# Self-attention softmax with the maximum subtracted by VectorE, one exponential per score bank, and the division moved behind the values

## The chip, the cores and the metric

The kernel runs on one Trainium2 chip, on all eight cores at once. The batch is split over the cores, which exchange nothing: each takes 4 of the 32 sequences of 64 tokens (256 rows of 512 numbers) and reads its own copy of all weights. The metric is the device time of the slowest core in microseconds (us); lower is better. PE is TensorE, DVE is VectorE, ACT is ScalarE, POOL is GpSimd, and SP issues the DMAs.

## The reference

Six blocks follow one another, each added to the running activations `x` after a layer norm: cross-attention, self-attention, feed-forward, cross-attention, self-attention, feed-forward. The change touches the two self-attentions alone. The first one computes

```python
def _L0_attn_ref(x, Wq, bq, Wk, bk, Wv, bv, Wo, bo):
    B, L, D, H = (32, 64, 512, 32)
    HD = D // H
    ...
    scores = jnp.einsum('bhqd,bhkd->bhqk', q, k) / math.sqrt(hd)
    causal = jnp.tril(jnp.ones((l, l), bool))
    scores = jnp.where(causal, scores, -jnp.inf)
    att = jax.nn.softmax(scores, axis=-1)
    out = jnp.einsum('bhqk,bhkd->bhqd', att, v)
    ...
    return out @ Wo.T + bo
```

The second has 8 key and value heads for its 32 query heads, a rotary embedding on queries and keys, and no biases. Everything is float32 in and out.

## The kernel before

**Precision.** Large products run in bfloat16 with every operand split into a high part (rounded to bfloat16) and a low part (what is left); a product is three passes, high by high, high by low and low by high. So almost every result that feeds another product leaves its PSUM bank twice: ACT writes the high part, and then DVE writes the low part as bank minus high part. Weights arrive by DMA as float32 in chunks; each chunk is split in four pieces, the high part by DVE (`tensor_copy`, L968) and the low part by POOL (`tensor_tensor`, L816).

**Order.** Each engine runs its instructions in the order in which they stand, and semaphores alone hold it. That order comes from one list of jobs. For the self-attentions and feed-forwards the list is written out by hand in the strings `FIRST` and `SECOND`; every token is one job, such as `as/3` (scores of bank 3), and `ev` is the place at which ACT and DVE take the oldest product that still waits in its bank. The pieces of the weight split are put between the jobs by `place_chunks` from a running sum of estimated PE times per job (`PE_TIME`), so the number and kind of jobs ahead of a place shift the pieces. Two PSUM banks (`proj`) serve all the projections in turn: PE may fill one only when what it held two fills ago has been taken.

**Self-attention, per layer.** A core has two tiles `t` of 128 rows (two sequences of 64 tokens each, `b` counts the sequences 0 to 3). The 32 heads make four score banks per tile, so there are eight bank jobs `A` per layer, 16 in the program. For one bank of 128 partitions x 512 numbers (8 groups of 64 keys), the steps are:

- `as`: PE writes the causal mask by a matmul with the identity (L1316) and adds 24 small products (L1322).
- `am`: DVE takes the negated maximum of each group (`tensor_reduce`, L1095).
- `ax`: ACT runs eight exponentials of 64 columns (L927), each with its group's maximum as bias and with an accumulated row sum, from PSUM into `sc`, a ring of `SLOTS` = 4 buffers.
- `an`: DVE inverts the eight sums (`reciprocal`, L1100) and multiplies the 512 probabilities by them (`tensor_tensor`, L1102), both operands in SBUF.
- `at`: PE turns the probabilities by four transposes (L1341), ACT takes the high part (L935) and DVE the low part (L1105).
- `ap`, one per sequence: once the four banks of the tile are turned, PE multiplies values by probabilities in 48 small matmuls of 64 columns with 32 output rows (L1352); ACT and DVE take high and low part of the 128 x 256 result into `satt` (L861, L1002).
- `ao`: PE multiplies by the output weight (12 matmuls), DVE adds to `x` (L1041).

The values are `sv` (DVE adds a bias at L1085 in the first layer, ACT L919 and DVE L1088 split it into `vx`), the queries and keys `sq` and `sk` (ACT L884, L888, L894; DVE L1045, L1052). In `FIRST` the products `vc/0` and `vc/1`, which the next cross-attention needs, stand among the bank jobs. `warm` jobs are matmuls whose result nobody reads. In the feed-forward, the job `down` needs all pieces of the chunks `down0` and `down1` from its first matmul on. The last feed-forward scales its activations by `z`, `zs` and `quant`, and multiplies in `y1`.

## Time and profile before

| what | value |
|---|---|
| time, median of 3 runs | 525.99 us (525.75 to 526.24) |
| span of the profiled execution, slowest core (core 3) | 525.0 us |
| spans of the eight cores | 519.1 to 525.0 us |
| PE busy | 412.8 us (79%) |
| DVE busy | 353.2 us (67%) |
| ACT busy | 228.1 us (43%) |
| POOL busy | 213.5 us (41%) |
| first self-attention, first score bank to the last `ao` | 153.2 to 218.0 us |
| second self-attention, first score bank to the last `ao` | 461.2 to 508.5 us |

The page divides the span into 40 slices. The first self-attention lies in slices 12 to 17, the second in 36 to 39. In both, PE is less busy than its mean while DVE is busier. Stamps below are microseconds from the start of the span, on core 3.

### The profile page before, as it was taken

What the parts mean: (1) busy time and instruction counts of PE and PEld (TensorE: products, weight loads), DVE (VectorE), ACT (ScalarE), POOL (GpSimd) and SP (SyncE); (2) the same over time, 40 slices, a digit from 0 to 9 for tenths busy, and PEclk for the clock granted to TensorE, in tenths of its full rate; (3) what the DMA queues carried; (4) which work ended last, traced back from release to release, by engine and by line L of the source; (5) the groups of instructions that cost most, each with busy time, mean ns of one, the idle gap of its engine ahead of it and who ended that gap; (6) DMA issues with size and microseconds to landing.
All of it is one profiled execution on the core that took longest, in us unless ns stands there. A gap on an engine that the chain in (4) does not pass through costs nothing.

```text
span 525.0 us, 11334 instructions; the slowest of 8 cores (519.1 to 525.0 us)
## 1 busy us (share of the span) xinstructions
PE 412.8 (79%) x3590; PEld 279.5 (53%) x3590; DVE 353.2 (67%) x776; ACT 228.1 (43%) x774; POOL 213.5 (41%) x194
## 2 busy tenths in 40 slices
PE   1767876968688937779789987898998997887672
PEld 1354655745476523565357665676775654655330
DVE  3454768787836775466757677698788676658863
ACT  2564745543046483131222564444453441259612
POOL 3244454354833231453427341364455241300941
PEclk9998879999878956899889999899999998977596
DMA  7582262224302122222223232044123210000001
GB/s 220 136 239 65 64 197 69 94 87 154 105 40 81 41 82 80 82 82 82 80 79 100 104 122 82 2 162 154 66 104 99 104 64 18 1 1 2 1 2 40
DMA packets 7705, 44.49 MB, mean 85 GB/s; under 512 B 992, under 2 KB 1120, under 8 KB 3424
## 3 DMA queue, kind: packets, MB, share of 16 engines
q1 hardware_dynamic: 7648, 43.77, 25.4%
q8 instruction: 31, 0.51, 0.4%
q14 instruction: 26, 0.21, 0.1%
HBM read 43.24 MB, written 0.52 MB: 83 GB/s over the span
## 4 chain that ended last, share of the span: by engine, by line
PE 42%; DVE 23%; issue 14%; ACT 14%; DMA 2%; POOL 2%; DVEq 1%; ACTq 0%; SPq 0%; POOLq 0%
PE banks L1184 36%; DVE ring L968 3%; ACT area L861 3%; DVE small L1009 2%; ACT area L868 2%; ACT area L927 2%; PE banks L1260 2%; DVE area L1002 2%; DMA stage<-w_wk 2%; DVE area L1027 2%; ACT area L873 1%; DVE area L1102 1%; PE banks L1341 1%; DVE small L981 1%; DVE small L1095 1%
## 5 line engine op out<-in xcount | busy, mean ns | idle before, releaser
L816 POOL TENSOR_TENSOR ring<-stage,ring 128x512 bf16<-128x512 f32 (+4 forms) x152 | 169.0, 1122 | 235.2 <-DVE ring L968 214.8
L1184 PE MATMUL banks<-xT,ring 128*128 128x256 bf16 (+1 forms) x1116 | 105.5, 254 | 15.1 <-DVE xT L1002 4.4
L1184 PEld LDWEIGHTS banks<-xT,ring 128*128 128x128 bf16 x1116 | 89.8, 102 | 27.6 <-issue 20.2
L1184 PE MATMUL banks<-ring,area 128*128 128x512 bf16 (+1 forms) x336 | 83.9, 399 | 3.1 <-DVE area L1002 2.8
L868 ACT ACTIVATE area<-banks,small 128x192 f32<-128x192 f32 x96 | 39.5, 417 | 88.5 <-DVE small L1009 88.5
L968 DVE CAST ring<-stage 128x512 bf16<-128x512 f32 (+4 forms) x132 | 72.7, 564 | 0.2
L1184 PEld LDWEIGHTS banks<-ring,area 128*128 128x128 bf16 (+1 forms) x336 | 33.7, 102 | 40.5 <-issue 11.7
L1002 DVE TENSOR_TENSOR area<-banks,area 128x256 bf16<-128x256 f32 (+4 forms) x76 | 33.6, 443 | 27.0 <-ACT area L861 26.7
L861 ACT ACTIVATE area<-banks 128x256 bf16<-128x256 f32 (+5 forms) x88 | 36.1, 411 | 33.6 <-PE banks L1184 25.9
L927 ACT ACTIVATE area<-banks,small 128x64 f32<-128x64 f32 x128 | 38.2, 337 | 9.3 <-DVE small L1095 9.3
L1027 DVE TENSOR_TENSOR area<-banks,area 128x512 bf16<-128x512 f32 x48 | 32.9, 685 | 6.1 <-ACT area L873 6.1
L1260 PE MATMUL banks<-consts_sb,normed 128*128 128x128 f32 x192 | 30.0, 278 | 8.7 <-DVE normed L1023 8.5
L1032 DVE TENSOR_TENSOR area<-banks,area 128x256 bf16<-128x256 f32 (+1 forms) x48 | 20.2, 420 | 20.3 <-ACT area L877 19.6
L1184 PE MATMUL banks<-area 96*128 96x192 bf16 (+1 forms) x192 | 25.1, 269 | 10.2 <-DVE area L1002 5.0
L873 ACT ACTIVATE area<-banks 128x512 bf16<-128x512 f32 x48 | 28.6, 596 | 6.7 <-PE banks L1260 5.8
L877 ACT ACTIVATE area<-banks 128x256 bf16<-128x256 f32 (+1 forms) x48 | 18.4, 383 | 27.1 <-PE banks L1184 26.5
L1260 PEld LDWEIGHTS banks<-consts_sb,normed 128*128 128x128 f32 x192 | 21.8, 143 | 15.0 <-issue 14.5
L927 ACT ACTIVATION_READ_ACCUMULATOR area<-banks,small 128x1 f32 x128 | 29.4, 230 | 0.0
L1184 PEld LDWEIGHTS banks<-area 96*128 96x128 bf16 (+1 forms) x192 | 19.3, 114 | 16.0 <-issue 14.3
L1022 DVE TENSOR_TENSOR normed<-area,small 128x256 f32<-128x256 f32 x48 | 21.8, 454 | 8.2 <-DVE small L1015 8.0
L1009 DVE TENSOR_REDUCE small<-banks 128x2 f32<-128x384 f32 x48 | 26.3, 548 | 1.3 <-PE banks L1184 1.3
L1341 PE MATMUL banks<-consts_sb,area 128*128 128x128 f32 x64 | 14.2, 362 | 15.1 <-DVE area L1102 14.5
(145 smaller groups left out, 626.4 us busy)
## 6 DMA issues: line engine op xcount, KB each, us to landing
stage<-w_wq SPq DMA_DIRECT2D x8, 1024.0 KB, 5.0
stage<-w_wo SPq DMA_DIRECT2D x8, 1024.0 KB, 4.9
stage<-w_wq SPq DMA_DIRECT2D x4, 768.0 KB, 8.8
stage<-w_wo SPq DMA_DIRECT2D x4, 768.0 KB, 5.3
stage<-w_a_wq SPq DMA_DIRECT2D x2, 1024.0 KB, 5.1
stage<-w_a_wo SPq DMA_DIRECT2D x2, 1024.0 KB, 4.8
stage<-w_up SPq DMA_DIRECT2D x2, 1024.0 KB, 5.1
stage<-w_down SPq DMA_DIRECT2D x2, 1024.0 KB, 4.9
```

The source lines that it names most:

```text
L816: pool.tensor_tensor(split(j.c, LO, j.cols), staged(j.c, j.cols), split(j.c, HI, j.cols), ALU.subtract).then_inc(sm["lo_pool"], 1)
L861: ins = act.activation(dst, src, ACT.Copy, scale=j.c.scale if k in ("kc", "kl") else 1.0)
L868: ins = act.activation(probs[:, j.U % 2, i, :], score[j.U % 2][:, i * KEYS:(i + 1) * KEYS], ACT.Exp, bias=negmax[j.U % 2][:, i:i + 1], acc ...
L873: act.activation(pT[:, j.U % 2, HI, :], turn, ACT.Copy).then_inc(sm["t_hi"], 1)
L927: ins = act.activation(sc[:, j.A % SLOTS, i], group_scores(j)[:, i], ACT.Exp, bias=smax[:, j.A % SLOTS, i:i + 1], accum_out=ssum[:, j.A % ...
L968: dve.tensor_copy(split(j.c, HI, j.cols), staged(j.c, j.cols)).then_inc(sm["hi_dve"], 1)
L1002: ins = dve.tensor_tensor(lo, src, hi, ALU.subtract)
L1009: dve.tensor_reduce(negmax[j.U % 2], score[j.U % 2][:, 0:2 * KEYS].rearrange("p (i k) -> p i k", i=2), AX.X, ALU.max, negate=True).then_in ...
L1022: dve.tensor_tensor(main, probs[:, j.U % 2, :, 0:S], rinv[j.U % 2].unsqueeze(2).to_broadcast([P, 2, S]), ALU.mult)
L1027: dve.tensor_tensor(pT[:, j.U % 2, LO, :], turn, pT[:, j.U % 2, HI, :], ALU.subtract).then_inc(sm["t_free"], 1)
L1184: mm = pe.matmul(ps, stat(s), mov(m), start=first and n == 0, stop=last and n == 2, skip_group_check=True)
L1260: mm = pe.transpose(turn[:, n * P:(n + 1) * P], normed[:, j.U % 2, n * P:(n + 1) * P], identf)
```

## The change

For each bank, DVE still takes the maxima, but then itself adds the negated maxima to the 512 scores, from PSUM into `sc` (new L1102). ACT runs one exponential over all 512 columns, in place in SBUF, without bias and without row sums (new L930). The step `an` is gone: the probabilities are turned undivided. The sums come from PE: `ap` gets eight more matmuls of 256 columns (new L1372), whose stationary operand `slot_ones` is a block of ones, and which write into the second half of the same bank the row sum of each attended value, in the same place. `ap` is now taken by DVE alone: a `reciprocal` over 128 x 256 sums (new L1111), and a product of attended value and inverse into float32 `whole32` (new L1113). A new job `aq` splits that into `satt`: high part by ACT, low part by DVE (new L1116). PE may overwrite a score bank once DVE has subtracted, where before it waited for ACT's exponentials. `ao` waits for the low parts. The `warm/2` ahead of the banks in `SECOND` is gone, and both strings are written anew around the bank jobs: on ACT, the exponential of bank 2 (`ax/2`) now stands ahead of the copies of `sk/1` (the `ev` behind it), and every `am` of DVE is followed at once by its subtraction.

```diff
+C_MASK, C_PERM, C_COS, C_SIN, C_EVEN, C_IDENT, C_SLOT, C_END = 0, 64, 192, 256, 320, 322, 450, 482
...
-xt1/0 ev xn1/1 sq/0 sk/0 ev ev xt1/1 ev as/0 sq/1 am/0 ax/0 as/1 ev am/1 ax/1 sk/1 as/2 as/3 an/0 am/2 an/1 ev at/0 ax/2 sv/0 am/3 ev an/2 at/1 as/4
+xt1/0 ev xn1/1 sq/0 sk/0 ev ev xt1/1 ev as/0 sq/1 am/0 ax/0 as/1 ev am/1 ax/1 sk/1 as/2 as/3 am/2 ax/2 ev at/0 am/3 ax/3 at/1 sv/0 as/4 at/2
...
+        slot_ones = consts[:, C_SLOT:C_END].bitcast(BF16)[:, 1:4 * HD:2]
...
                 elif k == "ax":
-                    act.wait_ge(sm["as_max"], j.A + 1)
...
-                    for i in range(GROUPS // 2):
-                        ins = act.activation(sc[:, j.A % SLOTS, i], group_scores(j)[:, i], ACT.Exp,
-                                             bias=smax[:, j.A % SLOTS, i:i + 1], accum_out=ssum[:, j.A % SLOTS, i:i + 1])
-                    ins.then_inc(sm["as_exp"], 1)
+                    act.wait_ge(sm["as_sub"], j.A + 1)
+                    at = sc[:, j.A % SLOTS].rearrange("p g k -> p (g k)")
+                    act.activation(at, at, ACT.Exp).then_inc(sm["as_exp"], 1)
+                elif k == "aq":
+                    act.wait_ge(sm["proj_free"], attended[j.a, j.b])
+                    act.activation(attended_part(j, HI), attended32(j)[0].rearrange("p (k t) -> p k t", k=KC), ACT.Copy).then_inc(sm["att_hi"], 1)
...
                 elif k == "am":
...
+                    dve.tensor_reduce(smax[:, at], group_scores(j), AX.X, ALU.max, negate=True).then_inc(sm["as_max"], 1)
                     if j.A >= SLOTS:
 
-                        dve.wait_ge(sm["as_exp"], j.A - SLOTS + 1)
...
+                        dve.wait_ge(sm["at_full"], j.A - SLOTS + 1)
+                    dve.wait_ge(sm["as_max"], j.A + 1)
+                    dve.tensor_tensor(sc[:, at], group_scores(j), smax[:, at].unsqueeze(2).to_broadcast([P, GROUPS // 2, L]), ALU.add).then_inc(sm["as_sub"], 1)
+                elif k == "ap":
+                    dve.wait_ge(sm["proj_full"], j.F + 1)
...
+                    dve.reciprocal(inverse, ps[:, KC * L:2 * KC * L]).then_inc(sm["att_r"], 1)
+                    dve.wait_ge(sm["att_r"], done + 1)
+                    dve.tensor_tensor(whole32, ps[:, 0:KC * L], inverse, ALU.mult).then_inc(sm["proj_free"], 1)
+                elif k == "aq":
+                    dve.wait_ge(sm["att_hi"], GB * j.a + j.b + 1)
+                    dve.tensor_tensor(attended_part(j, LO), attended32(j)[0].rearrange("p (k t) -> p k t", k=KC), attended_part(j, HI),
+                                      ALU.subtract).then_inc(sm["att_lo"], 1)
...
+                    for part in (HI, LO):
+                        for r in range(KC):
+                            mm = pe.matmul(ps[32 * r:32 * r + 32, KC * L:2 * KC * L], slot_ones,
+                                           spT[:, j.b % 2, part, r].rearrange("p x t -> p (x t)"), start=part == HI, stop=part == LO, skip_group_check=True)
...
-                    pe.wait_ge(sm["proj_free"], ready[1 if j.a == 0 else 4, "att", j.t])
+                    pe.wait_ge(sm["att_lo"], GB * j.a + 2 * j.t + 2)
```

On DVE in the first self-attention, from the maximum of bank 6 to the low part of sequence 1, now (L1097 maximum, L1102 subtraction, L1120 low part of a turned bank, L1111 and L1113 the division, L1116 low part of `aq`, L972 a weight piece):

```order
L1097 TENSOR_REDUCE small<-banks 128x8
L1102 TENSOR_TENSOR area<-banks,small 128x512
L1120 TENSOR_TENSOR area<-banks,area 128x2x256
L1111 RECIPROCAL area<-banks 128x256
L1113 TENSOR_TENSOR area<-banks,area 128x256
L972 CAST ring<-stage 128x512
L1097 TENSOR_REDUCE small<-banks 128x8
L1102 TENSOR_TENSOR area<-banks,small 128x512
L1116 TENSOR_TENSOR area<-area 128x4x64
L1111 RECIPROCAL area<-banks 128x256
L1113 TENSOR_TENSOR area<-banks,area 128x256
```

And the same stretch of DVE before, from the maximum of bank 7 on:

```order
L1095 TENSOR_REDUCE small<-banks 128x8
L968 CAST ring<-stage 128x512
L1105 TENSOR_TENSOR area<-banks,area 128x2x256
L1002 TENSOR_TENSOR area<-banks,area 128x4x64
L1105 TENSOR_TENSOR area<-banks,area 128x2x256
L1100 RECIPROCAL small<-small 128x8
L1102 TENSOR_TENSOR area<-area,small 128x512
```

The one low part of an attended result (L1002) has become a reciprocal, a product and a low part, and the normalization of whole banks is gone.

On DVE in the first feed-forward, around the last product ahead of `down/0` (the `e` of tile 1, whose low part is the second L1002; L1108 squares, L1111 splits the hidden values), before:

```order
L968 CAST ring<-stage 128x512
L1108 TENSOR_TENSOR k1T<-k1T 128x512
L1002 TENSOR_TENSOR vl<-banks,vl 128x2x128
L968 CAST ring<-stage 128x512
L1111 TENSOR_TENSOR k1T<-k1T 128x4x128
```

The same place now:

```order
L972 CAST ring<-stage 128x512
L1123 TENSOR_TENSOR k1T<-k1T 128x512
L1006 TENSOR_TENSOR vl<-banks,vl 128x2x128
L972 CAST ring<-stage 128x512 x2
L1126 TENSOR_TENSOR k1T<-k1T 128x4x128
```

The weight pieces stand one place later: the last piece of `down1`, which lay two casts ahead of L1108 before, is now the first of the two behind L1006.

On DVE near the end of the program, from the low part of the last attended result on, before (L1147 to L1152 are `z`, L1158 to L1163 are `zs`, L1166 is `quant`, L1041 the second `ao`):

```order
L1147 TENSOR_TENSOR small<-small 128x1
L1148 TENSOR_SCALAR k1T<-X,small 128x512
L1150 TENSOR_SCALAR small<-small 128x1
L1152 TENSOR_REDUCE small<-k1T 128x1
L1002 TENSOR_TENSOR area<-banks,area 128x4x64
L1158 TENSOR_SCALAR small<-small 128x1
L1160 RECIPROCAL small<-small 128x1
L1161 TENSOR_SCALAR small<-small 128x1
L1163 TENSOR_SCALAR small<-small 128x1
L1166 TENSOR_SCALAR v<-k1T 128x512
L1041 TENSOR_TENSOR X<-banks,X 128x512
```

The same place now, where L1045 is the second `ao`:

```order
L1162 TENSOR_TENSOR small<-small 128x1
L1163 TENSOR_SCALAR k1T<-X,small 128x512
L1165 TENSOR_SCALAR small<-small 128x1
L1167 TENSOR_REDUCE small<-k1T 128x1
L1045 TENSOR_TENSOR X<-banks,X 128x512
L1173 TENSOR_SCALAR small<-small 128x1
L1175 RECIPROCAL small<-small 128x1
L1176 TENSOR_SCALAR small<-small 128x1
L1178 TENSOR_SCALAR small<-small 128x1
L1181 TENSOR_SCALAR v<-k1T 128x512
```

The scaling and rounding of tile 0 stood ahead of the second `ao` on DVE and stand behind it now.

## Rows read from the trace of the kernel before

**Rows 1.** Page, costliest groups: line, engine, operation, shapes, count | busy us, mean ns | idle before, releaser.

```profile
L927 ACT ACTIVATE area<-banks,small 128x64 f32<-128x64 f32 x128 | 38.2, 337 | 9.3 <-DVE small L1095 9.3
...
L873 ACT ACTIVATE area<-banks 128x512 bf16<-128x512 f32 x48 | 28.6, 596 | 6.7 <-PE banks L1260 5.8
...
L1341 PE MATMUL banks<-consts_sb,area 128*128 128x128 f32 x64 | 14.2, 362 | 15.1 <-DVE area L1102 14.5
```

**Rows 2.** Windows: stretch, length, busy us (count) of PE, PEld, DVE, ACT, POOL, clock, DMA.

```profile
190.00:202.00 12.00, 5.14 (x109) 3.65 (x110) 9.44 (x18) 7.91 (x43) 4.07 (x4) 0.50 0.31 97
```

**Rows 3.** Timeline of PE, first self-attention: start, us, what, [idle before, releaser].

```profile
158.80 0.38 PE L1316 MATMUL banks<-maskb,consts_sb 128*128 128x512 bf16 x1
...
190.44 0.83 PE L1352 MATMUL banks<-area,vx 128*32 128x64 bf16 x48 [5.95 <-DVE area L1105]
...
201.67 4.87 PE L1184 MATMUL banks<-ring,area 128*128 128x512 bf16 x12 [1.32 <-DVE area L1002]
...
214.31 3.69 PE L1184 MATMUL banks<-ring,area 128*128 128x512 bf16 x12 [0.21 <-DVE area L1002]
```

**Rows 4.** Single lines of DVE: count: ns min/median/max, first and last start, shapes.

```profile
L1102 DVE TENSOR_TENSOR area<-area,small x16: 692/722/3492, 165.9 to 494.3; 128x512 f32<-128x512 f32 x16
L1105 DVE TENSOR_TENSOR area<-banks,area x16: 674/684/693, 169.8 to 497.7; 128x512 bf16<-128x512 f32 x16
```

**Rows 5.** Single lines of DVE, small operands: reciprocals of 2 and 8 columns, and an 8-column maximum.

```profile
L1015 DVE RECIPROCAL small<-small x48: 148/154/171, 52.0 to 436.3; 128x2 f32<-128x2 f32 x48
L1100 DVE RECIPROCAL small<-small x16: 184/193/204, 165.6 to 494.0; 128x8 f32<-128x8 f32 x16
L1115 DVE MAX8 small<-small x2: 165/168/170, 229.1 to 245.2; 128x8 f32<-128x8 f32 x2
```

**Rows 6.** Lines by shape, 130 to 240 us, DVE: 256 columns out of PSUM.

```profile
L1002 DVE TENSOR_TENSOR area<-banks,area 128x256 bf16<-128x256 f32 x4 | 1.7, 416 | 1.0 <-ACT area L861 1.0
```

**Rows 7.** Timeline of ACT: two copies of 512 columns from SBUF.

```profile
160.29 1.33 ACT L888 ACTIVATE area<-area,consts_sb 128x512 bf16<-128x512 f32 x2
```

**Rows 8.** Timeline of DVE, first self-attention.

```profile
163.06 0.68 DVE L1095 TENSOR_REDUCE small<-banks 128x8 f32<-128x512 f32 x1
163.66 2.04 DVE L968 CAST ring<-stage 128x512 bf16<-128x512 f32 x3
...
168.75 1.11 DVE L1052 SCALAR_TENSOR_TENSOR area<-banks,bqk_sb,area 128x128 bf16<-128x128 f32 x4
...
175.17 1.72 DVE L1088 TENSOR_TENSOR vx<-area,vx 64x256 bf16<-64x256 f32 x4 [1.94 <-ACT vx L919]
```

**Rows 9.** Timeline of DVE, first feed-forward: the cast behind the last low part.

```profile
240.52 0.42 DVE L968 CAST ring<-stage 128x512 bf16<-128x512 f32 x1
```

**Rows 10.** Timeline of POOL: the low part of that cast, and six in a row later.

```profile
241.08 1.15 POOL L816 TENSOR_TENSOR ring<-stage,ring 128x512 bf16<-128x512 f32 x1 [1.64 <-DVE ring L968]
...
277.43 7.51 POOL L816 TENSOR_TENSOR ring<-stage,ring 128x512 bf16<-128x512 f32 x6 [1.46 <-DVE ring L968]
```

**Rows 11.** Timeline of PE: `down/0`, and the queries of the second cross-attention.

```profile
239.23 5.34 PE L1184 MATMUL banks<-ring,k1T 128*128 128x512 bf16 x24
...
277.24 10.04 PE L1184 MATMUL banks<-xT,ring 128*128 128x256 bf16 x84 [0.59 <-DVE k1T L1000]
```

**Rows 12.** Timeline of DVE, second self-attention and what follows.

```profile
462.84 0.69 DVE L1095 TENSOR_REDUCE small<-banks 128x8 f32<-128x512 f32 x1 [1.85 <-PE banks L1322]
...
490.28 3.49 DVE L1102 TENSOR_TENSOR area<-area,small 128x512 f32<-128x512 f32 x1
...
508.55 0.69 DVE L1041 TENSOR_TENSOR X<-banks,X 128x512 f32<-128x512 f32 x1 [0.85 <-PE banks L1184]
...
509.49 0.68 DVE L981 BATCH_NORM_STATS2 small<-X 128x6 f32<-128x512 f32 x1
```

**Rows 13.** Timeline of PE, second self-attention: the two `ao`.

```profile
496.64 4.19 PE L1184 MATMUL banks<-ring,area 128*128 128x512 bf16 x12
...
505.69 2.75 PE L1184 MATMUL banks<-ring,area 128*128 128x512 bf16 x12 [1.26 <-DVE area L1002]
```

More of the change, by code:

```diff
@@ L293 @@
 stat4/0 | o/2.3.1 o/2.4.1 | o/2.5.1 o/2.6.1 xn4/0 | o/2.7.1 xt4/0 | o/3.0.1 o/3.1.1 o/3.2.1 o/3.3.1 ev o/3.4.1 o/3.5.1 o/3.6.1 o/3.7.1 add4/1 stat4/1
-xn4/1 sk/0 sq/0 ev ev rk/0 xt4/1 ev rq/0 ev sk/1 ev ev mk/0 sq/1 mq/0 as/0 am/0 as/1 ev ax/0 warm/2 am/1 rk/1 ax/1 rq/1 as/2 ev as/3 ev an/0 mk/1 am/2
-mq/1 an/1 ax/2 am/3 sv/0 at/0 an/2 as/4 ev ax/3 as/5 at/1 sv/1 am/4 an/3 ev at/2 ax/4 as/6 am/5 an/4 at/3 ax/5 am/6 wround as/7 ax/6 wsum ev an/5 am/7
-ap/0 ap/1 at/4 an/6 ev an/7 at/5 ax/7 ev at/6 at/7 ao/0 ev stat5/0 ap/2 ap/3 ev warm/0 warm/1 ao/1 z/0 ev zs/0 quant/0 qt/0 ev ev y1/0 stat5/1 ev z/1
+xn4/1 sk/0 sq/0 ev ev rk/0 xt4/1 ev rq/0 ev sk/1 ev ev mk/0 sq/1 mq/0 as/0 am/0 ax/0 as/1 ev am/1 ax/1 rk/1 rq/1 as/2 ev ev am/2 ax/2 mk/1 as/3
+mq/1 at/0 am/3 ax/3 sv/0 at/1 as/4 ev sv/1 at/2 am/4 ax/4 as/5 ev at/3 am/5 ax/5 wsum ev wround as/6 am/6 ax/6 ap/0 as/7 ap/1 am/7 ax/7 at/4 ev
+at/5 aq/0 ev at/6 aq/1 ao/0 at/7 ev ap/2 ap/3 stat5/0 ev ev warm/0 aq/2 aq/3 warm/1 ao/1 z/0 ev zs/0 quant/0 qt/0 ev ev y1/0 stat5/1 ev z/1
 gelu/0 zs/1 warm/0 quant/1 warm/1 warm/2 qt/1 ev y1/1 ev gelu/1
@@ L333, in plan_step @@
         p.put("warm", h=i, A=max((j.A + 1 for j in p.jobs if j.kind == "as" and j.h == i), default=0))
-    elif name in ("as", "am", "ax", "an", "at"):
+    elif name == "aq":
+        p.put("aq", a=a, b=i)
+    elif name in ("as", "am", "ax", "at"):
         p.put(name, a=a, t=i // KC, h=i % KC, A=first + i)
     elif name == "ap":
-        p.later("ap", made=(s, "att", i // 2), a=a, b=i, A=first + KC * (i // 2) + KC - 1)
+        p.later("ap", hi=False, a=a, b=i, A=first + KC * (i // 2) + KC - 1)
     elif name == "ao":
@@ L664, in fill_views @@
                 return [(ps.rearrange("p (k t) -> p k t", k=KC), xT[:, part, :, j.t * P:(j.t + 1) * P])]
-            if j.kind == "ap":
-                return [(ps[:, 0:KC * L].rearrange("p (k t) -> p k t", k=KC), satt[:, part, :, j.b * L:(j.b + 1) * L])]
             dst = fT if j.kind == "f" else eT
             return [(ps[:, 0:2 * P].rearrange("p (k t) -> p k t", k=2), dst[:, part, :, j.t * P:(j.t + 1) * P])]
-        PLAIN = ("kc", "kl", "vc", "vl", "q", "xt", "ap", "f", "e")
+        PLAIN = ("kc", "kl", "vc", "vl", "q", "xt", "f", "e")
         def self_values(j, part):
@@ L710, in turned_probs, with attended32, attended_part @@
             return spT[:, :, part, j.h].rearrange("p b x t -> p b (x t)")
+        def attended32(j):
+            return att32[:, j.b % 2, 0:KC * L], att32[:, j.b % 2, KC * L:2 * KC * L]
+        def attended_part(j, part):
+            return satt[:, part, :, j.b * L:(j.b + 1) * L]
         def turned_bank(j):
```

41 lines of the change are left out of this document (18 added, 23 removed).

## The prediction

> **What bounds the kernel now.** I read the windows of the two self-attentions first, then the timelines of PE and DVE there, then the single lines. PE waits in them: ahead of the transposes L1341 it sat idle for 15.1 us, 14.5 us of it for the normalization on DVE [rows 1]. In the stretch 190 to 202 us PE is busy for 5.14 of 12 us at half clock (0.50, that is 1.2 GHz), while DVE is busy for 9.44 us and ACT for 7.91 us [rows 2]. So neither self-attention is bound by PE's work: the chain goes maximum, exponentials, normalization, transposes, high part, low part, and DVE has two or three stations of it in one queue. The reader is to see in [rows 3] that PE waits 5.95 us for a low part of DVE before the first attended values, and 1.32 us for the last low part ahead of the first `ao`, which begins at 201.67 us, the second at 214.31 us. In the second layer they begin at 496.64 and at 505.69 us [rows 13].
>
> **What the change removes.** Per bank ACT does eight exponentials with their sum reads, issued about 0.29 us apart by the mean of 0.34 us and its overlap [rows 1], some 2.4 us. One pass over 512 columns from SBUF costs about 0.66 us, half of the pair in [rows 7]. That is 1.7 us less per bank, 27 us of ACT's time in 16 banks. DVE loses the small reciprocal (0.19 us, 0.29 with its wait) and the product with two SBUF operands, 0.69 us at least but up to 3.49 us [rows 4, 12]. That stretch appears only here, not where one operand is in PSUM: L1105 never exceeds 0.69 us [rows 4]. The Trainium skill (GPSIMD Engine Reference, Specifications) says that POOL and VectorE share interfaces to SBUF and contend on VectorE instructions with two SBUF inputs; the rows agree.
>
> **What it adds on DVE.** Per bank a subtraction out of PSUM, 0.69 us by L1105, issued 0.10 us behind the end of the maximum (0.68 us): the pair holds the queue for 1.4 us. Per sequence, eight in the program, the low part (0.42 us, [rows 6]) stays, and a product out of PSUM (0.42 us) and a reciprocal of 256 columns come on top. No row shows a wide reciprocal. Bound below: an ordinary pass over 256 columns, 0.42 us [rows 6]. Bound above: from 2 to 8 columns the reciprocal grows from 0.154 to 0.193 us [rows 5], 6.5 ns for each column, while an 8-column maximum needs only 0.168 us. Carried to 256 columns that is 0.15 + 254 x 0.0065 = 1.80 us. I take 1.80, as the two nearest rows are reciprocals and their spreads (148 to 171, 184 to 204 ns) don't touch. With gaps one division holds DVE for 1.80 + 0.10 + 0.35 = 2.25 us.
>
> The Trainium skill (VectorE: DVE Perf Modes, Walkthrough: the 8-slice pipeline in each mode) says that the reciprocal is an iterative divide with a repeat count of 8. Read as eight cycles a column at the 0.96 GHz that the page gives, that gives an estimate of 2.3 us for one, 0.5 us above mine, and with eight in series some 4 us more in the whole sum.
>
> **What it adds on PE.** Eight matmuls of 256 columns per sequence. The 512 columns of L1316 take 0.38 us at full clock [rows 3], so one of 256 about 0.19 us; 48 matmuls with 32 output rows took 0.83 us together [rows 3], far less than one by one, so four run side by side. Bounds 0.35 us (two rounds) to 1.4 us (one by one); I take 0.35. PE has idle time there, so I count it only where `ap` leads to a waiting DVE, and inside the checkpoints below.
>
> **First self-attention, up to the first `ao`.** Up to the maximum of bank 1 at 163.06 us [rows 8] nothing moves, since PE and ACT are on `sq/1`. From there I add up DVE's queue in its new order. Work: seven pairs, 10.0; six low parts of turned banks, 0.61 each, 3.7; the low part of `sk`, 1.0 [rows 8]; two values, 0.6 + 1.72 each [rows 8], 4.7; weight pieces, 5.0 (three together took 2.0 beside POOL, [rows 8]); two divisions, 4.5; two low parts of `aq`, 0.75. Sum 29.7. Waits: behind each subtraction DVE needs ACT's exponential and then a copy of 0.6 us [rows 1] before its next low part can run, 0.1 + 0.66 + 0.5 + 0.1 = 1.4 us, and nothing of another bank stands between. This comes three times (banks 1, 3 and 4 of the turn), 4.2. For `sk` it is 2.0, as ACT must do `ax/2` and then four copies; for the values 1.8 twice, as before (1.94 in [rows 8]); for the high part of `aq/0`, 1.2. Sum 11.0. 163.06 + 29.7 + 11.0 = 203.8 us, plus 0.25 to PE: the first `ao` begins at 204.05 instead of 201.67, **+2.4**.
>
> **Up to the second `ao`.** The first takes 4.87 us at the low clock of then [rows 3], to 208.9. The transposes of bank 7 now stand behind it, with high and low part, to 211.0; DVE adds and takes statistics until 213.1, casts two pieces to 213.8, and divides twice to 218.4. The product `vc/1` may start only when the first division has freed its bank (216.1) and takes 2.8 us or more; its bank is free at 220.5, and the second `ao` starts at 220.8 instead of 214.31: **+6.5** in all for this layer. What the exponentials saved is spent: ACT is no longer late, DVE is.
>
> **The feed-forward behind it.** The job list got shorter ahead, and the weight pieces stand a place later. `down/0` starts at 239.23 us [rows 11], directly behind the last `e`, since its last piece was ready. Now that piece's cast takes the place of the one at 240.52 us [rows 9], whose POOL part runs from 241.08 to 242.23 [rows 10]. With 0.25 us to PE, `down/0` starts at 242.5: **+3.2**, on PE's own path, with no cover. By the same shift, the last piece of the weight chunk that the fifth query of the next cross-attention needs is POOL's fourth in the run of six from 277.43 us (1.25 us each, [rows 10]) instead of the third: ready at 282.4 instead of 281.2. The fifth query starts 3 x 1.43 us behind 277.24 [rows 11], 281.5: **+1.1**.
>
> **Second self-attention.** From the first maximum at 462.84 us [rows 12]: eight pairs 11.4, seven low parts 4.3, rotations and masks of tile 1 4.2, values 2.3, weight mean 0.4, two divisions 4.5, two low parts of `aq` 0.8. Those have two SBUF operands and run beside POOL's rounding of the last weight, where L1102 took 3.49 us instead of 0.69 [rows 12]: none to 2.8 us more, I take 1.2. Work 29.1. Waits: the masks behind `ax/2` 2.3, turned bank 1 1.3, values 0.4 and 1.9, bank 4 behind `ap/1` 1.5, the rotated queries 0.3, sum 7.7. That gives 499.6, and the first `ao` at 499.8 instead of 496.64: +3.2. It takes 4.2 us [rows 13] to 504.0; bank 7 to 506.0; add and statistics to 508.2; two divisions to 512.7; two low parts to 513.5; the second `ao` at 513.8 instead of 505.69: **+8.1**.
>
> **The end.** Before, only one copy stood between the second `ao`'s add (508.55) and the last statistics (509.49) [rows 12]. Now `zs`, `quant` and `qt` of tile 0 stand behind that add too: four small operations 0.8, ACT's rounding and DVE's 1.5, the turn and its copy 1.1, against the 0.3 of the copy: **+3.1**.
>
> **Sum.** 6.5 + 3.2 + 1.1 + 8.1 + 3.1 = 22.0 us. The profiled execution spans 525.0 us and lies 1.0 under the median of 525.99, which I keep: 548.0 us.
>
> **Rivals.**
> 1. *The reciprocal is an ordinary pass (0.42 us).* Each division is 1.4 us shorter. Four in series ahead of each second `ao`: 5.5 us less, twice, 537.0. For it: small operands show latency more than rate; against it: [rows 5]. The Trainium skill (VectorE: DVE Perf Modes, The TRN2 errata) gives (N+151)/0.96 ns for a float32 two-tensor pass; at N = 8 that is 166 ns, which the maximum's 168 ns agrees with and the reciprocal's 193 does not.
> 2. *Faster than before: ACT's relief reaches the end.* If the reciprocal is an ordinary pass and DVE's new waits of 1.4 us are covered (two thirds of the 11.0 + 7.7 us vanish, 12.5), 537.0 - 12.5 gives 524.5, and less where the two-operand stretches of L1102 (up to 2.8 us, [rows 12]) stood on the path too. I put 521. It decides when DVE's queue is shorter than before by more than the 7.4 us of the shifted pieces and of the end. For it: 27 us of ACT work are gone. Against it: the order puts nothing between exponential and low part.
> 3. *The waits are longer.* Ones matmuls one by one (1 us each on four `ap` that DVE waits for) and POOL's contention at its upper bound: +5.6, about 554 to 556.
>
> **How the numbers follow.** Forecast 0.72 (its own range 541 to 555), rival 1 0.13, rival 2 0.10 (of which 0.03 within 0.2% of before), rival 3 0.05. The range 534 to 556 takes in the forecast, rival 1 and most of rival 3, and leaves out rival 2 and the tails, under 2 in 10. A measurement of this kernel can tell about 0.2% from no change. Slower 0.90, same 0.03, faster 0.07.
>
> **What would show it.** The line of the reciprocal at 128 x 256: 1.8 us or 0.42 us settles the largest term. The first and second `ao` at about 204 and 221, at 500 and 514 in the second layer plus the 10.8 us by which that layer starts later; an idle time of about 3 us ahead of `down/0` with POOL's last piece as its end; `quant` of tile 0 behind the second add. ACT's busy time should fall to about 200 us, DVE's rise by some 5 to 10. The prediction fails if the wide reciprocal is fast, or if DVE sits idle far less than the 18.7 us of waits counted here.

## The result and the profile after

The changed kernel takes 553.16 us (median, 552.85 to 553.56), the kernel before in the same comparison 525.87 us: a ratio of 1.0517, with an interval of 1.0502 to 1.0532. It is slower, as forecast, and 5.2 us later than the 548.0 us predicted. The profiled execution spans 551.3 us on core 3. In some executions the cores of one die run at a lower granted clock and the program takes some per cent longer; all times, medians and differences below leave these out.

Head of the page of the changed kernel, and of its costliest groups the new exponential; L1199 is the product line that was L1184:

```profile
PE 422.6 (77%) x3650; PEld 283.8 (51%) x3650; DVE 361.9 (66%) x776; ACT 199.3 (36%) x534; POOL 212.6 (39%) x194
...
L930 ACT ACTIVATE area<-area 128x512 f32<-128x512 f32 x16 | 10.1, 630 | 49.8 <-DVE area L1102 49.8
```

ACT lost 28.8 us of work, DVE gained 8.7. The second row answers to the 128 small exponentials of [rows 1]: 10.1 us where they took 38.2, and ACT sits idle for 49.8 us ahead of them, until DVE has subtracted. The relief bought idle time.

Single lines on core 3 (count: ns min/median/max, first and last start): reciprocal, its product, low part of `aq`, subtraction:

```profile
L1111 DVE RECIPROCAL area<-banks x8: 1748/1750/1757, 194.4 to 523.2; 128x256 f32<-128x256 f32 x8
...
L1113 DVE TENSOR_TENSOR area<-banks,area x8: 424/425/425, 196.2 to 525.1; 128x256 f32<-128x256 f32 x8
...
L1116 DVE TENSOR_TENSOR area<-area x8: 415/422/2017, 199.5 to 526.1; 128x256 bf16<-128x256 f32 x8
...
L1102 DVE TENSOR_TENSOR area<-banks,small x16: 691/692/692, 154.9 to 501.7; 128x512 f32<-128x512 f32 x16
```

The reciprocal takes 1.75 us each of eight times: the estimate of 1.80 from the slope between 2 and 8 columns holds, and an ordinary pass (0.42) is refuted. The subtraction out of PSUM never stretches, where the product of two SBUF operands that it replaces reached 3.49 us [rows 4].

Windows of DVE's queue from the second maximum to the low part that releases the first `ao`, per layer (stretch, length, busy us and count of PE, PEld, DVE, ACT, POOL, clock, DMA). The changed kernel, second layer and first:

```profile
473.15:512.65 39.50, 23.75 (x345) 17.13 (x344) 28.61 (x47) 13.57 (x29) 12.99 (x3) 0.61 0.00 1
163.10:203.80 40.70, 26.27 (x301) 15.12 (x300) 28.61 (x52) 13.16 (x29) 12.18 (x12) 0.71 0.19 65
```

The same two stretches of the kernel before, second layer and first:

```profile
462.84:496.50 33.66, 24.19 (x337) 17.51 (x337) 27.23 (x51) 27.15 (x148) 9.77 (x3) 0.65 0.01 1
...
163.10:201.60 38.50, 22.79 (x309) 13.75 (x305) 30.28 (x60) 26.36 (x134) 13.96 (x12) 0.75 0.12 42
```

In the first layer DVE is busy for 28.61 us instead of 30.28, and yet the first `ao` is later: its idle time rose from 8.2 to 12.1 us. In the second layer its work rose by 1.4 us and its idle time from 6.4 to 10.9. Of the waits of DVE over the whole program (line waited for: us, times, longest) the one that grew most is that of a turned bank's low part for ACT's copy. The changed kernel first, then the kernel before:

```profile
DVE area L1120 <- ACT area L939: 14.7, 7, 5.7
```

```profile
DVE area L1105 <- ACT area L935: 5.1, 5, 2.0
```

Only 6.7 of the 14.7 us lie in the two windows: three times 1.31 us in the first layer, where the wait was 1.98 us in all before, and 1.31 and 1.49 us in the second. The other two, 2.29 and 5.71 us, are for bank 7 and stand behind each layer's first `ao`. The longer one, on DVE in the second layer, with the add that follows it:

```profile
518.36 0.69 DVE L1120 TENSOR_TENSOR area<-banks,area 128x512 bf16<-128x512 f32 x1 [5.71 <-ACT area L939]
518.97 0.68 DVE L1045 TENSOR_TENSOR X<-banks,X 128x512 f32<-128x512 f32 x1
```

Timeline of DVE, changed kernel, first layer (start, us, what, [idle before, releaser]): the wait for the copies of `sk/1`, one of the three waits of a turned bank, and the divisions ahead of the second `ao`:

```profile
168.99 1.13 DVE L1056 SCALAR_TENSOR_TENSOR area<-banks,bqk_sb,area 128x128 bf16<-128x128 f32 x4 [1.86 <-ACT area L900]
...
180.47 0.69 DVE L1102 TENSOR_TENSOR area<-banks,small 128x512 f32<-128x512 f32 x1
182.47 0.69 DVE L1120 TENSOR_TENSOR area<-banks,area 128x512 bf16<-128x512 f32 x1 [1.31 <-ACT area L939]
...
211.14 1.75 DVE L1111 RECIPROCAL area<-banks 128x256 f32<-128x256 f32 x1
212.99 0.42 DVE L1113 TENSOR_TENSOR area<-banks,area 128x256 f32<-128x256 f32 x1
213.34 1.75 DVE L1111 RECIPROCAL area<-banks 128x256 f32<-128x256 f32 x1
215.19 0.42 DVE L1113 TENSOR_TENSOR area<-banks,area 128x256 f32<-128x256 f32 x1
```

Timeline of PE, changed kernel: ones matmuls, the second `ao` of the first layer, `down/0`, and the two `ao` of the second layer, which answer to [rows 3, 11, 13]:

```profile
209.24 0.41 PE L1372 MATMUL banks<-area,consts_sb 128*32 128x256 bf16 x8
...
220.58 2.75 PE L1199 MATMUL banks<-ring,area 128*128 128x512 bf16 x12 [1.18 <-DVE v L1006]
...
247.97 5.34 PE L1199 MATMUL banks<-ring,k1T 128*128 128x512 bf16 x24 [3.24 <-POOL ring L822]
...
512.79 4.28 PE L1199 MATMUL banks<-ring,area 128*128 128x512 bf16 x12 [6.97 <-DVE area L1116]
...
526.68 4.17 PE L1199 MATMUL banks<-ring,area 128*128 128x512 bf16 x12 [4.04 <-DVE area L1116]
```

Since clock and arrangement differ a little from core to core, the comparison of kernels goes by legs: the mean over eight cores of the time between the same events of each profiled execution. `am1` is the stamp of the first maximum, ao0 and ao1 the adds of the first layer's two `ao`, down the start of `down/0`, s the first scores of the second cross-attention, am2 the first maximum of the second layer, ao3 and ao4 its adds.

```
kernel           am1  ->ao0  ->ao1 ->down   ->s   ->am2  ->ao3  ->ao4  ->end    sum
before        153.35  50.22  11.96  21.11  48.07  175.08  37.38   7.61  16.40  521.17
after         152.81  54.26  14.86  24.51  50.52  174.06  45.98  12.06  20.37  549.41
e1_copy       153.06  51.76  13.52  24.56  50.32  174.62  42.29   7.90  19.67  537.70
e2_pieces     153.72  54.26  14.88  21.11  49.44  173.81  46.03  12.09  20.36  545.70
e3_tail       153.58  54.46  14.92  24.52  50.29  174.34  46.01  12.08  16.31  546.51
e4_no_ones    153.60  54.30  14.89  24.52  51.07  174.10  46.17  12.08  20.31  551.05
e5_order      153.59  49.90  14.58  24.55  51.94  173.88  41.70  12.25  20.18  542.59
e7_all        153.81  49.93  14.29  21.12  48.67  174.94  42.74  12.04  16.19  533.73
e8_all_copy   152.54  48.10  13.12  21.11  47.88  174.39  37.18   8.55  16.41  519.29
e9_at7        153.55  48.20  14.01  21.11  49.01  174.18  39.66  12.55  16.10  528.38
e10_lnexp     153.68  47.98  10.63  21.11  49.39  174.17  34.58   8.10  16.56  516.20
e11_at7_copy  152.63  46.22  11.50  21.11  47.69  175.20  35.41   8.56  16.61  514.94
e12 (Ln alone)153.06  51.30  12.35  24.53  52.17  173.72  41.80   7.51  19.43  535.85
```

From before to after: -0.5 ahead of the first bank, +4.0 and +2.9 in the first layer, +3.4, +2.5, -1.0 between, +8.6 and +4.5 in the second, +4.0 at the end: 28.2 us.

### The profile page after: what moved, and what is told of

The parts are those of the page before. It is cut to its first block, busy times and chain, and to the rows that moved or that the text cites. A ratio compares the mean times of both kernels' runs of the same rounds, so it can differ in the third digit from the quotient of the medians.

```text
span 551.3 us, 11207 instructions; the slowest of 8 cores (548.2 to 551.3 us)
## 1 busy us (share of the span) xinstructions
PE 422.6 (77%) x3650; PEld 283.8 (51%) x3650; DVE 361.9 (66%) x776; ACT 199.3 (36%) x534; POOL 212.6 (39%) x194
## 4 chain that ended last, share of the span: by engine, by line
PE 40%; DVE 25%; issue 15%; ACT 14%; DMA 2%; POOL 2%; DVEq 1%; ACTq 0%; SPq 0%; POOLq 0%
PE banks L1199 34%; DVE ring L972 4%; ACT area L874 2%; DVE small L1013 2%; ACT area L867 2%; DVE area L1111 2%; PE banks L1275 2%; DMA stage<-w_wk 2%; DVE area L1006 2%; DVE area L1031 2%; ACT area L879 1%; DVE area L1102 1%; DVE small L1097 1%; POOL ring L822 1%; ACT vx L925 1%
## 5 line engine op out<-in xcount | busy, mean ns | idle before, releaser
L1199 PE MATMUL banks<-xT,ring 128*128 128x256 bf16 (+1 forms) x1116 | 108.4, 259 | 15.8 <-DVE xT L1006 4.4
L1199 PEld LDWEIGHTS banks<-xT,ring 128*128 128x128 bf16 x1116 | 91.3, 104 | 29.4 <-issue 20.6
L1199 PE MATMUL banks<-ring,area 128*128 128x512 bf16 (+1 forms) x336 | 84.5, 401 | 13.8 <-DVE area L1116 12.4
L972 DVE CAST ring<-stage 128x512 bf16<-128x512 f32 (+4 forms) x132 | 71.6, 558 | 0.3
L874 ACT ACTIVATE area<-banks,small 128x192 f32<-128x192 f32 x96 | 39.6, 417 | 88.0 <-DVE small L1013 88.0
L1199 PEld LDWEIGHTS banks<-ring,area 128*128 128x128 bf16 (+1 forms) x336 | 33.8, 102 | 51.7 <-issue 23.3
L1006 DVE TENSOR_TENSOR area<-banks,area 128x256 bf16<-128x256 f32 (+4 forms) x68 | 30.3, 445 | 25.0 <-ACT area L867 24.7
L867 ACT ACTIVATE area<-banks 128x256 bf16<-128x256 f32 (+5 forms) x80 | 32.9, 411 | 24.2 <-PE banks L1199 23.8
L1199 PE MATMUL banks<-area 96*128 96x192 bf16 (+1 forms) x192 | 24.7, 266 | 9.6 <-DVE area L1006 5.1
L930 ACT ACTIVATE area<-area 128x512 f32<-128x512 f32 x16 | 10.1, 630 | 49.8 <-DVE area L1102 49.8
L1199 PEld LDWEIGHTS banks<-area 96*128 96x128 bf16 (+1 forms) x192 | 19.0, 113 | 15.2 <-issue 13.9
L826 POOL TENSOR_TENSOR small<-small 128x1 f32<-128x1 f32 x12 | 7.4, 615 | 41.1 <-DVE small L989 41.0
L1199 PE MATMUL banks<-k1T,area 128*128 128x192 bf16 x192 | 21.0, 246 | 0.8 <-DVE area L1006 0.8
```

The source lines that it names most:

```text
L867: ins = act.activation(dst, src, ACT.Copy, scale=j.c.scale if k in ("kc", "kl") else 1.0)
L874: ins = act.activation(probs[:, j.U % 2, i, :], score[j.U % 2][:, i * KEYS:(i + 1) * KEYS], ACT.Exp, bias=negmax[j.U % 2][:, i:i + 1], acc ...
L972: dve.tensor_copy(split(j.c, HI, j.cols), staged(j.c, j.cols)).then_inc(sm["hi_dve"], 1)
L1006: ins = dve.tensor_tensor(lo, src, hi, ALU.subtract)
L1199: mm = pe.matmul(ps, stat(s), mov(m), start=first and n == 0, stop=last and n == 2, skip_group_check=True)
```

## The experiments

Ratios are to the kernel before of the same comparison; us less or more are to the changed kernel's 553.16 us, which was timed in another comparison, so a difference of one or two us between comparisons is not to be read. Of the long job strings only the parts that differ are shown. The theory: the loss has four parts, the division on DVE, DVE's waits behind its subtractions, the shifted weight pieces, and the longer tail.

### The division alone: e1_copy

```diff
-                    dve.reciprocal(inverse, ps[:, KC * L:2 * KC * L]).then_inc(sm["att_r"], 1)
+                    dve.tensor_copy(inverse, ps[:, KC * L:2 * KC * L]).then_inc(sm["att_r"], 1)
```

> The changed kernel (553.2 us) with a plain copy out of PSUM in place of the 128x256 reciprocal, so the attended values are multiplied by the row sums instead of divided by them: only the price of that one instruction changes, 1.75 us to about 0.42. Theory (the wide reciprocal stands in DVE's queue on the path, eight times in series): 1.33 us less each, 10.6 us less, 542.5 us, with the second output product 5.3 us earlier in each layer. Rival (the reciprocal is covered, the loss is in the order of the queue and in shifted pieces): less than 3 us of gain, 550 us or more.

542.55 us (542.19 to 543.05), ratio 1.031 (1.0285 to 1.0334): 10.6 us less. L1111 of this kernel:

```profile
L1111 DVE COPY area<-banks x8: 414/416/424, 192.8 to 512.0; 128x256 f32<-128x256 f32 x8
```

This kernel leaves the division out: the attended values are multiplied by the sums. Eight times 1.33 us is 10.7, so the work removed and the time gained agree in sum, but not leg by leg. Each leg holds two divisions, 2.7 us: the ->ao1 leg gave only 1.3, the ->ao4 leg 4.2. The expected 5.3 us per layer came as 3.8 in the first and 7.9 in the second, so the agreement in sum is in part luck. PE, e1_copy, its last `ao`:

```profile
514.13 2.75 PE L1199 MATMUL banks<-ring,area 128*128 128x512 bf16 x12 [1.38 <-DVE area L1116]
```

After 1.38 us of idle time the product takes 2.75 us, at a granted clock of 1.00; in the changed kernel, after 4.04 us, it took 4.17 at 0.66. There the wait was paid twice, 1.4 us on top.

### The weight pieces: e2_pieces

In `place_chunks` every piece from `down0` to `wq1_11` is attached one place earlier, those of `down0` and `down1` two.

```diff
+    for k in reversed(moved):
+        back = 2 if placed[k][2] in ("down0", "down1") else 1
+        placed[k][0] = max(placed[k - back][0], start[placed[k][2]])
```

> The changed kernel with the weight pieces from down0 to wq1_11 put back to the places among the jobs that they have in the kernel before; all else as changed. Theory (the shifted last piece of down1 holds up down/0 for 3.2 us, the shifted query piece another 1.1 to 1.4): 4.5 us less, 548.7 us, and no idle time ahead of down/0 that POOL ends. The late keys' product (7.96 us at low clock where it was 5.40) tells whether the stall also costs clock: if so, some 2 us more, 546.5 us. Rival (the stall is made good later, as the next attention has slack): 552 to 553 us.

549.65 us (549.5 to 549.84), ratio 1.0445 (1.0407 to 1.0482): 3.5 less, where 4.5 was expected. PE, e2_pieces (L1208 is the product line):

```profile
241.54 0.83 PE L1208 MATMUL banks<-vl,ring 128*128 128x128 bf16 x12
242.21 5.34 PE L1208 MATMUL banks<-ring,k1T 128*128 128x512 bf16 x24
```

The stall of 3.24 us is gone, and the ->down leg is 21.11 us as before. The ->s leg recovered only 1.1 of its 2.5 us. The 546.5 us that the expectation named for a stall that also costs clock did not come.

### The tail: e3_tail

```diff
-ao/1 z/0 ev zs/0 quant/0 qt/0 ev ev y1/0 stat5/1
+ao/1 z/0 zs/0 quant/0 qt/0 ev ev ev y1/0 stat5/1
```

> The changed kernel with zs, quant and qt of tile 0 ahead of the place where DVE takes the second output product of the last self-attention, as in the kernel before. Theory (3.1 us were lost there by the order of DVE's queue alone): 3.0 us less, 550.2 us. Rival (that work is covered by PE's product at low clock anyway): within 0.7 us of 553.2.

548.99 us (547.91 to 550.33), ratio 1.0433 (1.0403 to 1.0462): 4.2 less, 4.1 of it in the last leg, where I had costed 3.1. DVE, changed kernel: the add of the last `ao` and the statistics that follow it.

```profile
530.95 0.69 DVE L1045 TENSOR_TENSOR X<-banks,X 128x512 f32<-128x512 f32 x1 [3.10 <-PE banks L1199]
...
533.37 0.43 DVE L1181 TENSOR_SCALAR v<-k1T 128x512 bf16<-128x512 f32 x1 [1.01 <-ACT k1T L958]
534.63 0.42 DVE L1184 COPY v<-banks 128x512 bf16<-128x512 bf16 x1 [0.84 <-PE banks L1423]
534.97 0.68 DVE L985 BATCH_NORM_STATS2 small<-X 128x6 f32<-128x512 f32 x1
```

From the add to the statistics are 4.02 us here, 0.94 before [rows 12]. That is the 3.1 counted. The fourth microsecond stands right behind them. PE and DVE, changed kernel, the product `y1` of tile 0 and what takes it:

```profile
535.20 1.86 PE L1429 MATMUL banks<-ring,v 128*128 128x512 bf16 x4 [0.68 <-DVE v L1184]
```

```profile
537.17 0.75 DVE L1187 SCALAR_TENSOR_TENSOR v<-banks,small,rows_sb 128x512 f32<-128x512 f32 x1 [0.97 <-PE banks L1429]
```

The product takes 1.86 us, at a granted clock of 0.50, and DVE waits 0.97 us for it. Before the change and in e3_tail it takes 1.02 us, and before the change DVE does not wait.

### The ones matmuls: e4_no_ones

The eight matmuls L1372 are left out (the loop over `HI`, `LO` and `r` in `ap`), and with them the row sums.

> The changed kernel without the eight matmuls with ones per sequence: the reciprocal reads what the bank held before, so the row sums are left out. Theory (they run four side by side in 0.36 us at full clock, and PE has time there): at most 0.4 us on each of four waits, 551.5 to 553 us. Rival (PE's added work on the path is what made it slower): 3 us or more less, 550 us or below.

555.13 us (553.83 to 555.63), ratio 1.0544 (1.0517 to 1.0572). That is 2.0 us more, where 551.5 to 553 was expected, and the two intervals of the ratio overlap. No leg gets shorter by 0.1 us; ->s grows by 0.55 and the stretch ahead of the first bank, where nothing was edited, by 0.8. So no cost of the sums on PE shows: they took 0.41 us per sequence at full clock.

### The waits behind the subtractions: e5_order

ACT's copies of `sk/1` go ahead of `ax/2`, and where two turned banks or another bank's pair were at hand, they go between a subtraction and the low part that waits for its exponential.

```diff
-sk/1 as/2 as/3 am/2 ax/2 ev at/0 am/3 ax/3 at/1 sv/0 as/4 at/2
-ev am/4 ax/4 at/3 sv/1
+sk/1 as/2 as/3 am/2 ev ax/2 at/0 at/1 am/3 ax/3 sv/0 as/4 at/2
+ev at/3 am/4 ax/4 sv/1
...
-as/6 ap/1 am/6 ax/6 at/4 ev as/7 am/7 ax/7 aq/0 ev
+as/6 ap/1 at/4 am/6 ax/6 ev as/7 am/7 aq/0 ax/7 ev
...
-mq/0 as/0 am/0 ax/0 as/1 ev am/1
+mq/0 as/0 as/1 ev am/0 ax/0 am/1
...
-am/2 ax/2 mk/1 as/3 mq/1 at/0 am/3 ax/3 sv/0 at/1
+am/2 mk/1 as/3 mq/1 ax/2 at/0 at/1 am/3 ax/3 sv/0
```

> The changed kernel with jobs swapped around the banks only: in both layers the turned copy of an earlier bank stands ahead of the next bank's maximum, subtraction and exponential; sk/1 and the raw copy of sq/1 stand ahead of the exponentials that held them up; the high part of aq/0 stands ahead of the last exponential. Nothing is added or removed. Theory (DVE sat idle 1.3 us behind three subtractions and 1.9 us for sk in the first layer, and 1.3, 1.3, 1.0 and 0.9 us in the second, because of that order): 5 to 6 us up to the first output product of the first layer and 3 us in the second, in all 7 to 9 us less, 545 us. Rival (DVE's work sets the pace, a wait taken away here comes back at the next product of PE): under 2 us, 551.5 us or more.

545.05 us (544.91 to 545.55), ratio 1.0381 (1.0348 to 1.0414): 8.1 less, -4.4 in the ->ao0 leg (5 to 6 expected) and -4.3 in the ->ao3 leg (3 expected), with not one instruction removed. DVE, e5_order, the same low parts:

```profile
167.40 1.12 DVE L1056 SCALAR_TENSOR_TENSOR area<-banks,bqk_sb,area 128x128 bf16<-128x128 f32 x4
168.80 1.29 DVE L1120 TENSOR_TENSOR area<-banks,area 128x512 bf16<-128x512 f32 x2 [0.28 <-ACT area L939]
...
177.78 0.69 DVE L1120 TENSOR_TENSOR area<-banks,area 128x512 bf16<-128x512 f32 x1
```

The waits of 1.86 and 1.31 us are gone or down to 0.28. But ->s is longer by 1.4 us, which no edit in that leg explains; the clock there is taken up below.

### The parts together: e7_all and e8_all_copy

e7_all joins e2, e3 and e5; e8_all_copy adds the copy of e1.

> The changed kernel with weight pieces where they were before, the end of the program ordered as before, and the swaps of the bank jobs, all three together; the arithmetic is that of the changed kernel. Theory (the losses are separate and add up): 553.2 less 3.4 to 4.5, less 4.0, less what the swaps alone give (7 to 9), 537 us. Rival (they share the same waits): 542 us or more. Either way slower than the 526 us of before, as the eight wide reciprocals stay.

> As the kernel with all three reorderings, and with a copy in place of the wide reciprocal (values multiplied by the row sums, not divided): what the change would be with a division that costs an ordinary pass. Theory (the reciprocals are 10.7 us in series and everything else has been put right): 526 to 527 us, the time of before. Rival A (the wide exponential then shows its 27 us of relief of ACT): 520 us or less. Rival B (product and low part of aq and the later bank 7 still cost): 531 us or more.

e7_all: 536.09 us (535.68 to 537.06), ratio 1.0214 (1.019 to 1.0238). The three gave 3.5 + 4.2 + 8.1 = 15.8 us apart, 17.1 together, and with e1's 10.6 the four parts alone add up to 26.4 of the 27.3 us lost. e8_all_copy, which leaves the division out, takes 523.64 us (522.39 to 524.46), ratio 0.9962 (0.9944 to 0.9979), 12.4 us less than e7_all. So with order, pieces and tail mended, and a reciprocal at the price of an ordinary pass, nothing of the loss is left: this kernel is 0.4% faster than before. Neither the 526 to 527 us of the theory nor the rival's 520 or less came; the copy gave 1.7 us more than the work it removes.

### Bank 7 ahead of the first `ao`: e9_at7 and e11_at7_copy

```diff
-at/6 ao/0 ev at/7 ev stat2/0
+at/6 at/7 ao/0 ev ev stat2/0
...
-aq/1 ao/0 at/7 ev ap/2
+aq/1 at/7 ao/0 ev ap/2
```

e9_at7 is e7_all with this; e11_at7_copy has the copy of e1 as well.

> As the kernel with all three reorderings, with the true reciprocal, and the transposes of bank 7 ahead of the first output product in both layers, as before. Theory (bank 7's turn, high and low part behind that product hold up the last two attended products by 2.4 us a layer): 4 to 5 us less than the kernel with the three reorderings alone. Rival (DVE is busy with the division of sequence 1 there, so the low part of bank 7 only pushes the output product back): within 1 us of it.

> The same kernel with a copy on DVE in place of the reciprocal (values multiplied by the row sums, not divided): the bound for any division on DVE. Theory (eight times 1.33 us in series, as with the unordered kernel, whose loss by them was 10.6 us): 521.5 to 523 us. Rival (with bank 7 moved, part of the reciprocals is covered): 525 us or more.

e9_at7: 532.34 us (531.91 to 532.63), ratio 1.0139 (1.0118 to 1.0161), 3.75 less than e7_all, a little under the 4 to 5 expected, mostly in ->ao3 (-3.1) and ->ao0 (-1.7). e11_at7_copy: 521.21 us (518.4 to 522.67), ratio 0.9903 (0.9873 to 0.9933), which leaves the division out.

### The division on ACT: e10_lnexp and e12_lnexp_alone

The inverse is the exponential of the negated logarithm, both on ACT; DVE keeps the product. e10_lnexp does this in e9_at7, e12_lnexp_alone in the changed kernel as it is. Both compute everything.

```diff
+                elif k == "ap":
+                    act.wait_ge(sm["proj_full"], j.F + 1)
...
+                    act.activation(inverse, proj[j.F % 2][:, KC * L:2 * KC * L], ACT.Ln).then_inc(sm["att_l"], 1)
+                    act.wait_ge(sm["att_l"], done + 1)
+                    act.activation(inverse, inverse, ACT.Exp, scale=-1.0).then_inc(sm["att_r"], 1)
...
-                    dve.reciprocal(inverse, ps[:, KC * L:2 * KC * L]).then_inc(sm["att_r"], 1)
```

> The kernel with the three reorderings and bank 7 ahead of the output product (532.3 us), with the reciprocal moved from DVE to ACT: ACT takes the logarithm of the row sums out of PSUM and the exponential of its negative, two passes over 256 columns; DVE keeps the product. The result is the full computation. Theory (what remains of the loss is 1.75 us of DVE's queue, eight times, and ACT has the time): DVE gains 1.85 us each, the two passes cost 0.8 us of waiting on some of them, 8 to 11 us less, 521 to 524 us and so faster than the 525.9 us of before. Rival (each switch between logarithm and exponential loads a table, 1.28 us in the row of the final activation, up to 16 times): 532 us or more.

> The changed kernel in its own order, with one edit: the inverse of the row sums is made by ScalarE, as a logarithm out of the bank and an exponential with scale -1 (0.38 and 0.42 us for 256 columns in the run before), and VectorE keeps only the product. The full computation. Theory (the wide reciprocal holds VectorE's queue, 1.75 us a division, and the reordering is a gain of its own beside it): the two layers' first ao come about 2 us and 3 to 4 us earlier, the two divisions in series ahead of each second ao give 1 to 4 us each, together 9 to 13 us: 540 to 544 us, beside 542.5 for the kernel whose reciprocal was a plain copy. Rival (ScalarE's two passes, 0.9 us with their gap, stand on the chain that sets the end, and in this order ScalarE is no freer than VectorE): half of the gain or more is given back, 547 us or above. Third (the move works only with the new order, since VectorE waits for ScalarE behind its subtractions anyway): no change within 1 us of 553.

e10_lnexp: 520.25 us (519.54 to 520.82), ratio 0.9891 (0.9868 to 0.9914). It beats both kernels, by 5.5 us the one before and by 32.9 the changed one. Single lines of ACT on core 3, and the table loads of the whole program on core 4:

```profile
L946 ACT ACTIVATE area<-banks x8: 365/381/385, 189.9 to 490.7; 128x256 f32<-128x256 f32 x8
...
L948 ACT ACTIVATE area<-area x8: 416/416/418, 190.4 to 491.2; 128x256 f32<-128x256 f32 x8
```

```profile
L876 ACT ACT_TABLE_LOAD x1 | 1.3, 1283 | 8.6 <-PE banks L1236 8.6
L979 ACT ACT_TABLE_LOAD x1 | 1.3, 1283 | 3.7 <-DVE v L1204 3.7
```

ACT does in 0.80 us what takes DVE 1.75, and changing between logarithm and exponential loads no table: the same two loads as before. Against e9_at7 the gain is 12.1 us, about what a copy on DVE gave there (11.1; the two intervals of the ratio overlap).

e12_lnexp_alone takes 539.0 and 539.9 us, against 525.0 to 526.7 for the kernel before, some 2.6% more. That is 13.7 us less than the changed kernel, a little below the 540 expected. A division moved frees 1.75 us and a gap of 0.10 on DVE, 14.8 us in eight, so by this estimate ACT's passes gave back about 1 us, and the move does not need the new order.

## Why the prediction held, and where it missed

**The sign and the main mechanism: right.** DVE's queue, with its waits for ACT's answers, decides both self-attentions, and ACT's relief did not reach the end. e8_all_copy and e10_lnexp are faster than the kernel before, so rival 2 failed here because of the reciprocal and the order. How much of their gain is ACT's relief and how much is the normalization that DVE no longer does, no run separates.

**The reciprocal: right.** 1.75 us against 1.80. Rival 1 fell by its own row, and rival 3 in its larger term, as the ones matmuls ran four at a time. My estimate of 2.3 us, worked out from the Trainium skill (VectorE: DVE Perf Modes, Walkthrough: the 8-slice pipeline in each mode) as eight cycles a column, was 0.55 us too high; the measurement decides, and the slope of [rows 5] was the better guide.

**Waits behind subtractions: right.** 1.31 us three times in the first layer against 1.4, and 1.86 against 2.0 for `sk/1`; the waits of that window add up to 11.2 us against 11.0. The first layer's first `ao` was put at 204.05 us and began at 203.90, its second at 220.8 and 220.58. The first took 2.75 us instead of the 4.87 I carried over, at full clock, and the place came out right because `vc/1` ran at half clock instead (5.28 us for the "2.8 or more"): two errors that cancel, which is luck. Over eight cores the layer lost 6.9 us, against 6.5.

**`down/0`: right.** +3.4 us in the leg, 3.2 predicted, and e2 takes all of it back. **Queries: the wait right, the leg not.** The wait for POOL's piece is 1.36 us on core 3 against 1.1, but the ->s leg grew by 2.5 us; the rest is a half clock, which this term did not hold. e2 leaves 1.4 of that. On PE, changed kernel, the products of this stretch:

```profile
278.55 7.96 PE L1199 MATMUL banks<-xT,wk 128*128 128x256 bf16 x48 [1.63 <-DVE xT L1006]
...
293.94 5.61 PE L1199 MATMUL banks<-xT,ring 128*128 128x256 bf16 x48 [1.36 <-POOL ring L822]
```

The first of them took 5.40 us before, at a granted clock of 1.00, and 7.96 here, at 0.66. All eight cores show 5.4 us before the change and in e8_all_copy, four show 8.0 in the changed kernel, five in e2_pieces, six in e4_no_ones and e5_order. It costs a core that shows it 2.6 us, but why the clock comes late there stays open: it was not the stall at `down/0`, since e2 removes that and this product is still slow.

**Second layer, first `ao`: the step that failed.** Predicted were 3.2 us up to its start on core 3. The stretch from 473.15 to 512.79 us takes 39.6 us, 33.8 before: +5.8. The named waits of DVE in it add up to 9.4 us where I counted 7.7, and the one stretched low part beside POOL cost 1.6 us where I took 1.2; some 0.6 us are small gaps that I can't name. The wait that I left out stands at the start of the stretch, the stretch at its end (DVE, changed kernel):

```profile
475.95 0.69 DVE L1063 TENSOR_TENSOR area<-banks,consts_sb 128x512 f32<-128x512 f32 x1 [1.31 <-ACT area L907]
...
507.40 0.42 DVE L1116 TENSOR_TENSOR area<-area 128x256 bf16<-128x256 f32 x1
...
509.94 0.68 DVE L1120 TENSOR_TENSOR area<-banks,area 128x512 bf16<-128x512 f32 x1
510.63 2.02 DVE L1116 TENSOR_TENSOR area<-area 128x256 bf16<-128x256 f32 x1
```

In `SECOND` ACT's copy of `sq/1` stands behind `ax/0`, so DVE waits for it behind its first subtraction; I had counted such a wait only for the banks and for tile 1's masks.

The legs end at the adds. The first add of the second layer now also waits for bank 7 (two microseconds, which my working had), so 5.1 us were due in ->ao3: measured 7.7 on core 3 and 8.6 in the mean, since core 3's leg was already 0.7 us above the mean before (38.1 against 37.4). In ->ao4 3.0 us were due, 4.4 came on core 3: the missing 1.4 is the half clock behind PE's wait, which my sum did not hold there. **The end: mis-sized,** 3.1 for 4.0, the rest being the half clock of `y1` shown under e3_tail. **Ones matmuls: right,** 0.41 us against 0.35, and e4 shows no cost of it. That only operations with two SBUF operands stretch was too narrow a reading of [rows 4]: the last section has the casts.

The legs' errors: first layer 0.4, `down` 0.2, queries 1.4, second layer 5.0, end 0.9, and -1.5 for the two stretches ->am1 and ->am2 that came out shorter, for which I had no term: 6.2 in the mean span before rounding, 5.2 in the median. Half clock, which my sum held only for the first `ao` of each layer, is in three of them: the queries, the last `ao` and the end.

## What to carry to other kernels

When one engine takes over work to relieve another, list what stands directly behind the new instruction on its queue and whether that waits for an answer to it: here order alone (e7_all) gave back 17 of the 27 us lost, and no engine did less work. Price a wide operation from the slope of its narrow rows, and ask whether an engine that the change has made idle can do it in another form; the reciprocal by logarithm and exponential on ACT, together with the new order, made the same change a gain of 1.1%, and without that order 13.7 us of the loss came back. A hand-placed schedule is tied to the job list that it was tuned with: removing jobs shifted weight pieces by one place, and that alone cost 3.4 us at `down/0`.
